# Moving the second layer norm's ScalarE instruction behind the exponentials of its slot

## The diff under test

Only ScalarE's list is changed, in slot 5 of each step from t = 1 to t = 31. The normalised tile is written after the two exponentials of pair 5 instead of before them. Its waits (for the reciprocal deviation, and for TensorE's transposes of the tile before) move with it. Nothing is added or taken away, and `finish()` stays as it is.

```diff
--- before.py
+++ after.py
@@ -671,12 +671,6 @@
                             act.wait_ge(hq_v, 9 * f - 2)
                         act.wait_ge(gu_mm, Q * f + q + 1)
                         act.activation(eh[:, quarter], ps_g[q % 2][:, 0:QF], ACT.Tanh, scale=0.5).then_inc(th_a, 1)
-                    if before and k == 5:
-                        act.wait_ge(ln2_p, 4 * e + 4)
-                        if some(e):
-                            act.wait_ge(xqT_mm, e)
-                        act.activation(xn, x1[1 - par], ACT.Identity, bias=nm2[:, :], scale=rs2[:, :])\
-                           .then_inc(xln2_a, 1)
                     if own:
                         act.wait_ge(max_v, PAIRS * t + k + 1)
                         for s in range(2):
@@ -688,6 +682,12 @@
                         layer_norm1_out(2, 0)
                     if own and ahead and k == 4:
                         layer_norm1_out(t + 3, 1 - par)
+                    if before and k == 5:
+                        act.wait_ge(ln2_p, 4 * e + 4)
+                        if some(e):
+                            act.wait_ge(xqT_mm, e)
+                        act.activation(xn, x1[1 - par], ACT.Identity, bias=nm2[:, :], scale=rs2[:, :])\
+                           .then_inc(xln2_a, 1)
                     if turn_at(t, k, 0) is not None:
                         chunk_hi(turn_at(t, k, 0))
                     if down and k == 2:
```

## What the kernel has to compute

```python
x = x + cross_attention(layernorm(x), ctx_768, Wq, Wk, Wv, Wo, bo)   # 16 heads of 64
x = x + ffn(layernorm(x), w_gate, w_up, w_down)
# ffn: every operand is rounded block by block (16 values) to FP4 and scaled back
#   scale = max(|block|) / 6;  value -> nearest of 0, 0.5, 1, 1.5, 2, 3, 4, 6, with its sign, times scale
#   h = silu(xq @ w_gate.T) * (xq @ w_up.T);  out = quantised(h) @ w_down.T
```

## The kernel as it stood

| | |
|---|---|
| median of three runs | 885.79 us (885.29 to 887.63) |
| the profiled execution's own time | 887.63 us |
| its span, from first to last instruction | 885.5 us |
| TensorE matmul busy | 834.0 us, 94% of the span |
| VectorE busy | 709.2 us, 80% |
| ScalarE busy | 525.7 us, 59% |
| GpSimd busy | 539.2 us, 61% |
| mean granted TensorE clock | 0.988 of full speed |

### Its profile

One profiled execution on the slowest core, in us unless ns is written; L12 is line 12 of the kernel. 1 busy time (PEld: TensorE's weight loads), 2 busy tenths in 40 slices (PEclk: granted clock), 3 DMA queues, 4 the chain that ended last, 5 costly groups with the idle time before them and its releaser, 6 DMA issues.

```text
span 885.5 us, 19161 instructions
## 1 busy us (share of the span) xinstructions
PE 834.0 (94%) x6278; PEld 805.2 (91%) x6278; DVE 709.2 (80%) x2157; ACT 525.7 (59%) x1878; POOL 539.2 (61%) x810
## 2 busy tenths in 40 slices
PE   4887799999999999999999999999999999999986
PEld 4766789999988999999998999999999999999985
DVE  5659788877877888887877888887778788888887
ACT  4555466666665666667565666666666666666531
POOL 6437766765644666675653766665644577666644
PEclk9889999999999999999999999999999999999999
DMA  8101000001010000001000000000100000000000
GB/s 248 37 25 45 1 20 13 24 14 48 8 37 19 13 26 13 26 13 43 13 31 25 7 24 14 24 14 13 50 7 19 13 14 25 14 19 14 7 7 19
DMA packets 20137, 23.14 MB, mean 26 GB/s; under 512 B 2658, under 2 KB 18250, under 8 KB 20042
## 3 DMA queue, kind: packets, MB, share of 16 engines
q1 hardware_dynamic: 20042, 21.94, 8.2%
HBM read 17.74 MB, written 4.19 MB: 25 GB/s over the span
## 4 chain that ended last, share of the span: by engine, by line
PE 81%; DVE 11%; POOL 3%; issue 2%; ACT 2%; DVEq 0%; POOLq 0%; ACTq 0%
PE ps_g L1246 12%; PE ps_s L1203 11%; PE ps_q L1161 10%; PE ps_t L1213 7%; PE ps_o L1226 7%; PE ps_o L1228 7%; PE ps_o L1227 7%; PE ps_g L1124 3%; PE ps_m L1089 3%; PE ps_m L1260 3%; PE ps_m L1262 2%; PE ps_m L1261 2%; PE ps_q L1124 2%; DVE negmax L884 1%; DVE pT_lo L737 1%
## 5 line engine op out<-in xcount | busy, mean ns | idle before, releaser
L511 POOL TENSOR_TENSOR probs<-probs,rsum 128x308 f32<-128x308 f32 x256 | 179.5, 702 | 244.5 <-DVE rsum L848 244.1
L684 ACT ACTIVATE probs<-ps_s,negmax 128x154 f32<-128x154 f32 x512 | 194.7, 386 | 190.2 <-DVE negmax L884 188.4
L884 DVE TENSOR_REDUCE negmax<-ps_s 128x2 f32<-128x308 f32 x256 | 121.1, 473 | 92.5 <-PE ps_s L1203 91.6
L1226 PE MATMUL ps_o<-B_sb,pT_lo 128*128 128x256 f32 x640 | 180.9, 283 | 0.9 <-DVE x_both L939 0.6
L1228 PE MATMUL ps_o<-B_sb,pT_hi 128*128 128x256 f32 x640 | 180.6, 282 | 0.0
L1227 PE MATMUL ps_o<-B_sb,pT_hi 128*128 128x256 f32 x640 | 180.3, 282 | 0.0
L737 DVE TENSOR_TENSOR pT_lo<-ps_t,pT_hi 128x256 fp32r<-128x256 f32 (+1 forms) x256 | 122.9, 480 | 34.4 <-ACT pT_hi L572 34.0
L1246 PE MATMUL ps_g<-WGU,xqT_hi 128*128 128x352 f32 x504 | 131.8, 343 | 2.0 <-DVE B_sb L737 1.7
L1213 PE MATMUL ps_t<-ident,probs 128*128 128x128 f32 x640 | 112.8, 274 | 15.4 <-DVE pT_lo L737 13.2
L1226 PEld LDWEIGHTS ps_o<-B_sb,pT_lo 128*128 128x128 f32 x640 | 121.1, 189 | 1.4 <-issue 0.8
L1228 PEld LDWEIGHTS ps_o<-B_sb,pT_hi 128*128 128x128 f32 x640 | 121.4, 190 | 0.0
(11 more groups left out here) (228 smaller groups left out, 2213.8 us busy)
## 6 DMA issues: line engine op xcount, KB each, us to landing
xa<-in_x_dram SPq DMA_DIRECT2D x33, 128.0 KB, 2.2
xr<-in_x_dram SPq DMA_DIRECT2D x32, 128.0 KB, 2.0
out_dram<-y_xn SPq DMA_DIRECT2D x30, 128.0 KB, 1.7
W_sb<-in_L_xattn_Wk_dram SPq DMA_DIRECT2D x4, 512.0 KB, 4.6
W_sb<-in_L_xattn_Wv_dram SPq DMA_DIRECT2D x3, 512.0 KB, 3.3
probs<-in_L_xattn_Wq_dram SPq DMA_DIRECT2D x2, 512.0 KB, 8.0
Wo_sb<-in_L_xattn_Wo_dram SPq DMA_DIRECT2D x1, 1024.0 KB, 9.2
VT<-in_L_ffn_w_down_dram SPq DMA_DIRECT2D x2, 352.0 KB, 3.9
```

What stands on the lines that cost most here:

```text
L511: pool.tensor_tensor(unit, unit, rsum[:, 2 * u:2 * u + 2].unsqueeze(2) .to_broadcast([P, 2, M]), ALU.mult).then_inc(norm_p, 1)
L684: ins = act.activation(probs[:, h, 0:M], ps_s[k % 2][:, s * M:(s + 1) * M], ACT.Exp, bias=negmax[:, h:h + 1], accum_out=sums[:, h:h + 1])
L884: dve.tensor_reduce(negmax[:, 2 * k:2 * k + 2], ps_s[k % 2][:, 0:UM].rearrange("p (h m) -> p h m", h=2), AX_X, ALU.max, negate=True).then_ ...
L1226: pe.matmul(ps_o[:, 0:C], lo[:, j, :], w[:, 0:C], start=first, stop=False)
```

## Timing with the edit

Slower: a run takes 1.8% more time than it did.

The changed kernel takes 903.02 us (median; 901.35 to 903.94), the kernel before 885.68 us (885.29 to 887.63). The ratio is 1.0182 with a 95% interval of 1.0162 to 1.0203: it is 1.8% slower, by about 16 us (14.3 to 18.0). The quotient of the two medians is higher, 1.0196 or 17.3 us: each median is over four executions, and three more of the changed kernel took 904.46, 901.01 and 900.97 us. The forecast was 900.8 us, in a range of 897.3 to 904.5. The profiled execution took 904.46 us; the page of it gives its span and what its engines did.

What follows compares the result with a forecast made beforehand. TensorE was taken as the bound, busy 74.92 of 75.00 us in ordinary steps, so VectorE's lateness goes into the time. 12 x 0.85 + 9 x 0.53 = 15.0 us on 885.8 gives 900.8 us, range 897.3 to 904.5.

Steps and rivals of the forecast that it cites:

- Where the wait is and how it goes on: VectorE idles at L764 for the normalised tile; TensorE's transposes (L1213, slots 6 and 7) then idle about 15 us more.
- Odd steps: VectorE 0.87 us late in 12 odd steps; TensorE loses 0.65 us in slot 6, 0.85 us in total per step.
- Even steps: VectorE 0.53 us late in 9 even steps; TensorE loses 0.29 us by slot 6, 0.53 us in total per step.
- The nine covered steps: Steps 6, 7, 8, 14, 15, 16, 22, 23, 24, around batch changes: taken as 0, up to 0.2 us between them.
- Step 1: Normalised tile 1.16 us late; the 1.17 us tensor_scalar meets GpSimd and should become short: 0, or 1.4 us if too late.
- The sum: Over all steps, 12 x 0.85 + 9 x 0.53 = 15.0 us slower, 900.8 us; chance 0.80.
- Hidden anyway: Rival: the tile is late but TensorE's starts at L1213 stay, set by something else: 885.8 us; chance 0.03.
- faster: Rival: slot 5's exponentials come earlier and TensorE follows, winning 2.1 us: 883.7 us; chance 0.02.
- Half-hidden: Rival: TensorE's queue depth hides 0.16 us of each loss in 21 steps, 3.4 us less: 897.4 us; chance 0.08.
- Collisions: Rival: VectorE's small instructions in slots 5 to 8 meet GpSimd's, 6 us on top: 906 us; chance 0.07, clock included.
- the clock: Same 906 us rival, chance 0.07 together: TensorE's new waits lower its clock, as over 90 to 100 us (0.83, about 1.7 us).

Runs made afterwards that it cites:

- the second: Changed kernel, but VectorE takes the block maxima from the residual tile and does not wait for ScalarE's normalised tile: 884.91 us, ratio 0.9982.
- fourth experiments: Kernel before, with two extra 32-column ScalarE instructions between the normalised tile and the exponentials of slot 5: 885.74 us, ratio 0.9993.
- the first try at slot 7: Kernel before, with VectorE's L784 and L789 on the normalised tile moved behind the maximum and low parts of slot 7: 893.90 us, ratio 1.0088.

## Afterwards

### Why the prediction was right, and where it was off

- *Where the wait is and how it goes on.* L764 was to idle about 0.5 us in even and 0.85 to 0.9 us in odd steps. It idles 0.46 and 0.78. The text had taken the lateness of VectorE (0.53 and 0.87) for the idle time; VectorE is late by 0.87 in step 11, but 0.09 of that is the overlap with the instruction before. The step of the argument holds, the number given for the bracket was too high.
- *Odd steps.* 0.85 us forecast, 0.89 measured on the mean. Slot 6 took the 0.65 us as worked out. Most of the missing 0.04 is the restart behind a wait that had not been there in slot 7: the transposes last 0.52 us instead of 0.49 (352.27 above). The 11 steps from 3 to 29 make 0.4 us of it.
- *Even steps.* 0.53 forecast, 0.51 to 0.55 measured. They waited in slot 7 already, so there was no new restart.
- *The nine covered steps.* Six are covered. In 8, 16 and 24 the idle time of 0.28 us took only part of the delay, and 0.17 us went through in each, 0.5 us where the text allowed 0.2 for all nine. This term was sized too small, because I had asked only after the probability transposes. VectorE and TensorE, slot 6 of step 16, in the changed kernel:

```profile
482.24 0.68 DVE L737 TENSOR_TENSOR B_sb<-ps_q,B_sb 128x512 fp32r<-128x512 f32 x1
...
482.41 0.60 PE L1097 MATMUL ps_m<-ident,xa 128*128 128x128 f32 x4
483.18 1.07 PE L1124 MATMUL ps_q<-Wo_sb,VT 128*64 128x256 f32 x5 [0.17 <-issue]
```

  The low part of a folded value block comes next on VectorE, late by what the idle time left over (it starts 0.39 us after `negmax`, as before), and TensorE can't fill the bank `ps_q` again before it: it starts at 483.18 with 0.17 us of idle time ahead, 0.26 us after the end of the low part. The kernel before shows that there was no cover here at all:

```profile
474.66 0.68 DVE L737 TENSOR_TENSOR B_sb<-ps_q,B_sb 128x512 fp32r<-128x512 f32 x1
...
475.60 1.28 PE L1124 MATMUL ps_q<-Wo_sb,VT 128*64 128x256 f32 x6
```

  TensorE started 0.26 us after the end of the low part (474.66 + 0.68) there too, so all that was left of VectorE's lateness went through.
- *Step 1.* The tensor_scalar of 1.17 us was to win against GpSimd by 0.05 us and become short. It did. VectorE and then GpSimd, slot 5 of step 1, in the changed kernel:

```profile
88.36 0.42 DVE L764 TENSOR_REDUCE scales<-y_xn 128x16 f32<-128x256 f32 x1 [1.07 <-ACT y_xn L689]
88.82 0.17 DVE L770 TENSOR_SCALAR scales<-scales 128x16 f32<-128x16 f32 x1
...
88.87 1.67 POOL L479 TENSOR_TENSOR VT<-VT,hc 128x704 f32<-128x704 f32 x1
```

It takes 0.17 us, 0.05 ahead of GpSimd's next instruction, and the step lost 0.01 us. With so small a margin this was luck as much as foresight.
- *The sum.* 15.0 us forecast, 16.8 in the span of the profiled executions, about 16 by the ratio over all of them. Of the 1.8 us between them the odd steps have 0.4, steps 8, 16 and 24 have 0.5, and 0.6 stood before step 2, which is the spread of the opening. The remaining 0.3 lies behind the start of step 31 (1.04 us against 0.85) and in the rounding of the steps.
- *The rivals.* "Hidden anyway" and "faster" fell with the second and fourth experiments. "Half-hidden" fell with the step lengths: it wanted 0.16 us less than the forecast in each of 21 steps, and of the 20 that the table measures none is below it by more than 0.02. "Collisions" did not happen by this change: no VectorE or GpSimd instruction lasts over 0.1 us longer than its counterpart in the kernel before. Nor did the clock fall: from 100 to 800 us it is 1.00 in both kernels, over 90 to 100 us 0.83 in both. Yet the first try at slot 7 shows that its price was real, and higher than the half microsecond put to it.

### What to carry to other kernels

Where the engine that bounds the kernel is full, ask of a moved instruction who reads it first in time, and follow that reader's queue to the next thing that the full engine waits for; the mean busy share of the engine that it moves on (here 59%) says nothing. An instruction that sits in time in which its engine waits anyway is free there, and moving it behind the thing waited for turns all of its time, and the time of what it now follows, into lateness. Before a wait is relieved, look at what stands second behind it, and at whose shared ports the moved work will meet.

### What was not expected of the hardware

When GpSimd's work was shifted by about one microsecond, both engines stretched in the same slot: VectorE's L778 by 0.39 us and L784 by 0.35 us, and GpSimd's L532 by 0.66 us. I had put the price of such a meeting at about half a microsecond for one instruction, not at three at once.
